# Gathering every embedding row of the later blocks in a recommender kernel, in place of a lookup by one-hot products

**Profiler page.** How to read it: one execution, slowest core, us unless ns; L and a number is a source line. 1 busy time by engine, 2 the same in 40 slices (tenths; PEclk the granted TensorE clock), 3 DMA queues, 4 the chain that set the end, 5 groups by cost and what they waited for, 6 DMA issues and landing times.

```text
span 412.3 us, 7414 instructions
## 1 busy us (share of the span) xinstructions
PE 376.5 (91%) x2864; PEld 316.5 (77%) x2864; DVE 271.5 (66%) x461; ACT 247.0 (60%) x396; POOL 238.9 (58%) x231
## 2 busy tenths in 40 slices
PE   0389877996999998999999999999999999999996
PEld 0377665885789986888889988888889888878894
DVE  3859996775665665785765666857676566654762
ACT  3356555635666577635776588627766687555542
POOL 6877777487477777287777774487777720000000
PEclk9879998998999999999999999999999999999999
DMA  8945667299666667398877767597886756586502
GB/s 230 283 128 152 199 200 226 76 312 267 188 206 182 195 205 218 99 288 240 256 250 193 211 185 223 156 266 240 255 254 180 225 165 205 205 252 204 172 29 99
DMA packets 33618, 83.68 MB, mean 203 GB/s; under 512 B 6640, under 2 KB 12976, under 8 KB 33072
## 3 DMA queue, kind: packets, MB, share of 16 engines
q1 hardware_dynamic: 26416, 75.86, 58.5%
q0 software_dynamic: 7168, 7.35, 9.3%
HBM read 74.90 MB, written 8.29 MB: 202 GB/s over the span
## 4 chain that ended last, share of the span: by engine, by line
PE 73%; POOL 13%; issue 5%; DMA 4%; DVE 2%; ACT 2%; SPq 1%; POOLq 0%
PE h1p L678 15%; PE h1p L680 15%; PE h1p L679 15%; POOL emb L427 13%; PE misc L747 4%; PE misc L671 4%; PE misc L673 3%; PE misc L672 3%; PE misc L680 3%; PE misc L678 3%; PE misc L679 3%; DMA emb<-tables_dram,idx 2%; PE misc L715 2%; PE misc L703 2%; DMA gc<-gram_scratch 1%
## 5 line engine op out<-in xcount | busy, mean ns | idle before, releaser
L427 POOL DMA_INDIRECT emb<-tables_dram,idx x224 | 238.1, 1063 | 93.1 <-issue 65.9
L563 DVE TENSOR_TENSOR wsplit<-wraw,wsplit 128x512 fp32r<-128x512 f32 (+1 forms) x224 | 144.5, 688 | 62.0 <-ACT wsplit L445 61.2
L445 ACT CAST wsplit<-wraw 128x1024 fp32r<-128x1024 f32 (+1 forms) x112 | 117.2, 1049 | 34.2 <-PE h1p L680 21.3
L678 PE MATMUL h1p<-wsplit,xhi 128*128 128x512 f32 x256 | 105.8, 413 | 0.0
L680 PE MATMUL h1p<-wsplit,xhi 128*128 128x512 f32 x256 | 102.3, 400 | 0.1
L679 PE MATMUL h1p<-wsplit,xlo 128*128 128x512 f32 x256 | 102.4, 400 | 0.0
L680 PEld LDWEIGHTS h1p<-wsplit,xhi 128*128 128x128 f32 x256 | 49.0, 191 | 12.0
L678 PEld LDWEIGHTS h1p<-wsplit,xhi 128*128 128x128 f32 x256 | 48.9, 191 | 10.6 <-issue 0.4
L457 ACT COPY z<-misc 64x256 f32<-64x256 f32 (+1 forms) x120 | 46.7, 389 | 16.7 <-DVE xlo L569 15.7
L679 PEld LDWEIGHTS h1p<-wsplit,xlo 128*128 128x128 f32 x256 | 49.0, 191 | 10.0
L671 PE MATMUL misc<-h1hi,wsplit 128*128 128x256 f32 x128 | 36.3, 284 | 0.7 <-issue 0.7
(11 more groups left out here) (48 smaller groups left out, 464.3 us busy)
## 6 DMA issues: line engine op xcount, KB each, us to landing
wraw<-w_dram SPq DMA_DIRECT2D x96, 512.0 KB, 4.2
wraw<-w_dram SPq DMA_DIRECT2D x16, 500.0 KB, 3.7
wraw<-tables_dram SPq DMA_DIRECT2D x8, 512.0 KB, 4.6
gram_scratch<-dg SPq DMA_DIRECT2D x4, 1024.0 KB, 5.1
out_dram<-res SPq DMA_DIRECT2D x16, 250.0 KB, 2.4
emb<-tables_dram,idx POOLq DMA_INDIRECT x224, 3.7
xb<-xt_dram SPq DMA_DIRECT2D x8, 256.0 KB, 5.2
gc<-gram_scratch SPq DMA_DIRECT2D x16, 64.0 KB, 4.0
```

The costliest lines, as they stand in the source:

```text
L427: nc.gpsimd.indirect_dma_start(emb[:, n % 2, k, t, f * D:(f + 1) * D], None, tables, bass.IndirectOffsetOnAxis(ap=idx[:, BT * n + t, 2 * k ...
L445: nc.scalar.copy(whi(u % RING, w), wraw[:, u % RAWS, 0:w]).then_inc(s_whi, 1)
L563: last = nc.vector.tensor_tensor(wlo(u % RING)[:, part], wraw[:, u % RAWS, part], whi(u % RING)[:, part].bitcast(fp32), ALU.subtract)
L678: nc.tensor.matmul(dst, hi, whi(slot)[:, cols], start=start, stop=False, skip_group_check=True)
```

**Starting point.**

- time, median of 3: 413.26 us
- time of the profiled execution: 414.1 us
- its span in the trace: 412.3 us
- granted TensorE clock, mean: 0.982
- TensorE busy: 376.5 us (91%)
- VectorE busy: 271.5 us (66%)
- ScalarE busy: 247.0 us (60%)
- GpSimd busy: 238.9 us (58%)
- gathers: 224, mean 1063 ns
- HBM read: 74.90 MB

**Task.**

```python
# B=1024 samples, F=32 features, V=1000 values, D=64; H1, H2, OUT = 1024, 512, 1000; all fp32
e = emb_tables[jnp.arange(F)[None, :], x]              # (B, 32, 64)
gram = jnp.einsum('bid,bjd->bij', e, e)
iu, ju = jnp.triu_indices(F, k=1)
cross = gram[:, iu, ju]                                # (B, 496)
h = jnp.concatenate([e.reshape(B, F * D), cross], axis=1)
h = jax.nn.relu(h @ W1 + b1)
h = jax.nn.relu(h @ W2 + b2)
return jax.nn.sigmoid(h @ W3 + b3)
```

**Change tried.** All 16 tiles of blocks 1 to 3 are gathered; the lookups of tile 15, their compares and their table loads are left out for these blocks. The first block keeps its five lookups. The steps of a later block then begin with tile 0 instead of tile 15, the second pair (`tr`, n, 1) is transposed one step sooner and ahead of two of the transposed results, and `move` stands one step sooner after `rest`. GpSimd no longer waits at chosen steps (`released_by` goes): the gathers of a pair into a buffer wait only for the transposes that read it last, in the wait's new form those of the same pair one block earlier. The rows of the pair products are converted in two halves of two tiles, and the first pair step waits for the first half alone.

```diff
--- before.py
+++ after.py
@@ -9,8 +9,9 @@
 BLOCKS = B // NB
 BT = NB // P
 KT = F * D // P
-GT = 15
-LOOKED_UP = ((11, 12, 13, 14, 15),) + ((15,),) * (BLOCKS - 1)
+GT = 16
+LOOKED_UP = ((11, 12, 13, 14, 15),) + ((),) * (BLOCKS - 1)
+FIRST = tuple(tiles[0] if tiles else 0 for tiles in LOOKED_UP)
 GATHERED = tuple(KT - len(tiles) for tiles in LOOKED_UP)
 VC = 8
 QB = NB // 4
@@ -70,50 +71,47 @@
         yield from emb(0, 4)
 
     def later_block(n):
-        yield from emb(n, 15)
+        yield from emb(n, 0)
         yield ("th", n - 1, 0)
-        yield ("th", n - 1, 1)
-        yield from emb(n, 0)
-        yield ("th", n - 1, 2)
         yield ("tr", n, 1)
         yield from emb(n, 1)
+        yield ("th", n - 1, 1)
+        yield ("th", n - 1, 2)
+        yield from emb(n, 2)
         yield ("th", n - 1, 3)
         yield from l2(n - 1, 0)
         yield ("tr", n, 2)
-        yield from emb(n, 2)
+        yield from emb(n, 3)
         yield from l2(n - 1, 1)
-        yield from emb(n, 3)
+        yield from emb(n, 4)
         yield from l2(n - 1, 2)
         yield ("tr", n, 3)
-        yield from emb(n, 4)
+        yield from emb(n, 5)
         yield from l2(n - 1, 3)
         yield ("tr", n, 4)
-        yield from emb(n, 5)
+        yield from emb(n, 6)
         yield from l3(n - 1, 0)
         yield ("tr", n, 5)
-        yield from emb(n, 6)
+        yield from emb(n, 7)
         yield ("tr", n, 6)
         yield from l3(n - 1, 1)
         yield ("tr", n, 7)
-        yield from emb(n, 7, 8)
+        yield from emb(n, 8, 9)
 
     def products(n):
         more = n + 1 < BLOCKS
         yield ("gram", n)
-        yield from emb(n, 5 if n == 0 else 9)
+        yield from emb(n, 5 if n == 0 else 10)
         yield ("rest", n)
-        yield from emb(n, 6 if n == 0 else 10)
-        if more:
-            yield ("ones", n + 1, 0, 0, VC)
-        yield from emb(n, *((7, 8) if n == 0 else (11, 12)))
+        yield from emb(n, 6 if n == 0 else 11)
+        yield from emb(n, 7 if n == 0 else 12)
         yield ("move", n)
+        yield from emb(n, 8 if n == 0 else 13)
         yield from l3(n - 1, 2)
-        yield from emb(n, *((9, 10) if n == 0 else (13,)))
+        yield from emb(n, *((9, 10) if n == 0 else (14,)))
         yield ("pairs", n)
-        if more:
-            yield ("look", n + 1, 15)
         if n > 0:
-            yield from emb(n, 14)
+            yield from emb(n, 15)
         if more:
             yield ("tr", n + 1, 0)
         for k in range(CROSS):
@@ -136,18 +134,6 @@
         yield from l2(BLOCKS - 1, k)
     for k in range(4):
         yield from l3(BLOCKS - 1, k)
-
-
-def released_by(n, m):
-
-    if n == 0 or (n, m) == (1, 0):
-        return None
-    if m == 0:
-        return ("l2", n - 2, 3)
-    done = (("gram", 0), ("emb", 0, 9), ("pair", 0, 1), ("emb", 1, 15), ("emb", 1, 1), ("l2", 0, 1), ("l2", 0, 2)) if n == 1 else \
-        (("gram", n - 1), ("emb", n - 1, 11), ("emb", n - 1, 14), ("pair", n - 1, 3), ("emb", n, 1), ("l2", n - 1, 1),
-         ("l2", n - 1, 2))
-    return done[m - 1]
 
 
 def recsys_kernel(nc, x, xt, tables, w1, w2, b2, w3, b3, ident_in, out):
@@ -381,7 +367,7 @@
                 if kind == "move":
                     sp.wait_ge(s_gdw, 16 * (n + 1))
                     if n > 0:
-                        sp.wait_ge(s_gclo, n)
+                        sp.wait_ge(s_gclo, 2 * n)
                     else:
                         sp.wait_ge(s_gcones, 1)
                     for kk in range(4):
@@ -411,19 +397,13 @@
             gathers = [(n, k, t, f) for n in range(BLOCKS) for k in range(GATHERED[n])
                        for t in range(BT) for f in range(2)]
             for g, (n, k, t, f) in enumerate(gathers):
-                if (k % 2, t, f) == (0, 0, 0) and released_by(n, k // 2) is not None:
-                    done = released_by(n, k // 2)
-                    if done[0] == "gram":
-                        pool.wait_ge(s_gram, GROUPS * (done[1] + 1))
-                    else:
-                        pool.wait_ge(s_used, used_after(*done))
                 m = k // 2
                 if g == 0:
                     pool.wait_ge(s_idx, 1)
                 if (n, k, t, f) == (1, 0, 0, 0):
                     pool.wait_ge(s_idx, 2)
-                if n >= 2 and (k % 2, t, f) == (0, 0, 0) and ("tr", n - 2, m) in TR:
-                    pool.wait_ge(s_t, TR["tr", n - 2, m] + 1)
+                if n >= 2 and (k % 2, t, f) == (0, 0, 0):
+                    pool.wait_ge(s_t, TR["tr", n - 1, m] + 1)
                 nc.gpsimd.indirect_dma_start(
                     emb[:, n % 2, k, t, f * D:(f + 1) * D], None, tables,
                     bass.IndirectOffsetOnAxis(ap=idx[:, BT * n + t, 2 * k + f:2 * k + f + 1], axis=0),
@@ -476,8 +456,10 @@
                 act.wait_ge(s_gc, 128 * (n + 1))
                 if n > 0:
                     act.wait_ge(s_used, used_after("pair", n - 1, CROSS - 1))
-                nc.scalar.copy(gchi[:].rearrange("p s (t c q) -> p (s t) c q", t=BT, c=4),
-                               gc[:].rearrange("p c s (t q) -> p (s t) c q", t=BT)).then_inc(s_gchi, 1)
+                for i in range(2):
+                    nc.scalar.copy(gchi[:, two_tiles(i), :].rearrange("p s (t c q) -> p (s t) c q", t=BT, c=4),
+                                   gc[:, :, two_tiles(i), :].rearrange("p c s (t q) -> p (s t) c q",
+                                                                       t=BT)).then_inc(s_gchi, 1)
 
             def h1_out(n):
 
@@ -588,11 +570,13 @@
                     last.then_inc(s_dgv, 1)
 
             def pairs_lo(n):
-                dve.wait_ge(s_gchi, n + 1)
-                nc.vector.tensor_tensor(gclo[:].rearrange("p s (t c q) -> p (s t) c q", t=BT, c=4),
-                                        gc[:].rearrange("p c s (t q) -> p (s t) c q", t=BT),
-                                        gchi[:].bitcast(fp32).rearrange("p s (t c q) -> p (s t) c q", t=BT, c=4),
-                                        ALU.subtract).then_inc(s_gclo, 1)
+                for i in range(2):
+                    dve.wait_ge(s_gchi, 2 * n + i + 1)
+                    nc.vector.tensor_tensor(gclo[:, two_tiles(i), :].rearrange("p s (t c q) -> p (s t) c q", t=BT, c=4),
+                                            gc[:, :, two_tiles(i), :].rearrange("p c s (t q) -> p (s t) c q", t=BT),
+                                            gchi[:, two_tiles(i), :].bitcast(fp32).rearrange(
+                                                "p s (t c q) -> p (s t) c q", t=BT, c=4),
+                                            ALU.subtract).then_inc(s_gclo, 1)
 
             def split(full, hi, lo, j, full_at, hi_sem, hi_at, lo_sem):
 
@@ -756,9 +740,9 @@
                         pe.wait_ge(s_xlo, READY["tr", n, k // 2] + 1)
                     hi, lo = xhi[:, k, :], xlo[:, k, :]
                 else:
-                    pe.wait_ge(s_gclo, n + 1)
+                    pe.wait_ge(s_gclo, 2 * n + k // 2 + 1)
                     hi, lo = gchi[:, k, :], gclo[:, k, :]
-                first, final = (kind, k) == ("emb", LOOKED_UP[n][0]), (kind, k) == ("pair", CROSS - 1)
+                first, final = (kind, k) == ("emb", FIRST[n]), (kind, k) == ("pair", CROSS - 1)
                 for half in range(2):
                     for t in range(BT):
                         b = 2 * half + t
```

**Forecast.** TensorE, 91% busy, was taken to bound the kernel where the change acts, with gathers deciding in the second block. Gains of 3.2 + 3.8 less 0.7 and 0.5 gave 5.8 us, so 407.4 us, range 404.6 to 410.8.

**Outcome.** Faster: a run takes 1.5% less time than it did.

The kernel after takes 406.93 us (median of ten runs, 405.58 to 408.48), against 412.94 us for the kernel before on the same occasions (411.42 to 415.85). The ratio is 0.985, with a 95% interval from 0.982 to 0.988: faster by about 6.0 us. The predicted time was 407.4 us.

What follows compares the result with a forecast made beforehand.

Steps and rivals of the forecast that it cites:

- The first lookup goes, and the wait for the pair rows is mostly gone with it, so TensorE comes about 5 us earlier: Second block: without the first lookup and most of the 3.70 us pair-row wait, TensorE reaches the last gather's transposes 5 us earlier.
- The reason given for a shorter chain: First pair step: no compares ahead of the dg copies and the first half converted alone, so the 3.70 us wait mostly goes.
- The last gather of the second block lands at about 155.3 us and TensorE is there first, so the stage is worth 3.2 us: Second block: the last gather lands 3.2 us sooner and TensorE waits for it, so the gain is 3.2 us, not 5.6.
- Taking the pauses away: Second block: GpSimd's pauses of 4.48 and 4.37 us shrink to 0.3; the queue runs 8.2 us ahead, more gathers take 5.0 back.
- Two lookups go at full price, 3.8 us, against 0.7 us for transposes and 0.5 us for the bank: Behind the second block's stage: two lookups save 3.8 us; six transposes cost 0.7, the third transposed result's earlier bank need 0.5.
- The warned-of way to a slower kernel: Second and third block: twelve more gathers fall behind TensorE, with waits and lowered clock, about 416 us; chance of slower 0.05.

**Why the prediction was right in size, and wrong in how the time came.**

The time moved as forecast (407.4 us predicted, 406.93 measured, 412.94 before; 5.8 us of gain forecast, 6.0 measured). Its reasons held only in part, and the main cause is not the one that the sum was built on.

**The main cause is the shorter trip of the pair rows in the first block.** TensorE waits there for the gram values to come back from HBM and be split. Fetched one step sooner and converted in halves, with everything else as before, they let the kernel run in 407.73 us; from the first gram product to the end its trace is 4.69 us shorter than that of before, out of the 6.04 us that the whole change has. It works in two ways: the first pair step comes 2.4 us sooner after the gram product (25.18 us against 27.59), and since TensorE now waits 1.29 us instead of 3.70, its granted clock stays at 1.00 in the next 4 us, where it was 0.61 before (17 products instead of 11, about 1.4 us). Before, the fetch stood behind a weight load that waited for VectorE, and VectorE was busy with compares for 3.23 us, so it was issued 1.6 us after the store had landed. With the two parts it is issued 0.02 us after the landing, though the compares still run, and the rows arrive 1.45 us sooner; the halves bring the other 0.96 us. With the conversion made whole again in the changed kernel, 0.97 us came back at this place (the time rose by 2.7 us, more than this place explains). All of this is read from one trace of each kernel, and the two parts were not run one without the other.

**"The first lookup goes, and the wait for the pair rows is mostly gone with it, so TensorE comes about 5 us earlier": this step failed.** The wait stayed at 3.40 us, against 3.70. The reason given for a shorter chain was that no compares stand ahead of the copies of the gram product; but in the trace of before they start at 84.2 us, after the store's issue at 82.38 us, and what they delayed was the fetch. The stretch from the gram product to the pair step is set by the chain of copies, store (4.91 us), fetch (3.25 us of issue, 6.39 us to land) and conversion (1.35 us), not by TensorE's work. So the lookup of 1.91 us was taken out of time that TensorE would have waited anyway. It can even cost: behind the long wait the clock stood at 0.58. With this one lookup put back, the stretch kept its length (25.32 against 25.29 us), the wait was 1.51 us, the clock stayed at 1.00, and the second gram product came 1.71 us sooner. That kernel also has four gathers fewer in the second block. In the changed kernel the last gather lands about 151.7 us, so of the 1.4 us that the clock took, about 1.1 us would, as an estimate from these times, have become a wait for that gather; no run separates the two. Nor does every wait without a lookup cost clock: with GpSimd's pauses kept it was 2.95 us, and the clock stayed at 1.00. The prediction counted the shorter chain and the removed lookup as gains of one engine; they are two paths that meet at one wait, and only the later one counts.

**"The last gather of the second block lands at about 155.3 us and TensorE is there first, so the stage is worth 3.2 us": right number, wrong route.** The stage from the first gram product to the second did shrink by 3.27 us. But no transposes in it wait for a gather. The gathers were sized about right: counted from the first gram product, the last one is issued 3.25 us sooner than before (77.70 against 80.95 us) and lands about 3.7 us sooner. What was wrong is TensorE's path: it arrives at these transposes 2.1 us sooner (82.09 against 84.23 us), not 5, because of the wait above, and so comes 0.3 us after the last gather has landed. The gain of the stage is these 2.1 us and the wait of 1.29 us for the gather that is gone, less 0.16 us between the transposes and the second gram product, where two more transposes stand. That a path put 2.9 us wrong left the number standing is luck: the two paths ended almost together.

**Taking the pauses away was rightly seen as needed.** With the pauses kept and 64 gathers a block, TensorE waited 6.67 us for the last gather of the second block, ran behind it at a clock of 0.50, and the kernel took 419.29 us. In the changed kernel no gather waits for TensorE, though the wait that is left names transposes of one block earlier, where the buffer was last read two blocks earlier. Without the swap, taking the pauses away is worth 1.5 us (411.48 us).

**"Two lookups go at full price, 3.8 us, against 0.7 us for transposes and 0.5 us for the bank": the price was about right, the cost was too low.** The 0.7 us are the price of all six transposes, of which only four fall behind the second gram product (0.44 us). Against the kernel that keeps the lookups and has all the rest, the stretches with the second and third lookup are 2.02 and 1.53 us shorter, 3.55 together. The stretches of transposed results and layers that follow are 64.43 us instead of 63.70, twice 0.73 us: 0.22 us for two more transposes, a wait of 0.31 us for the bank of the second pair, and 0.2 us in the new order that wasn't traced further. With the 1.88 us that the swap loses in the first two stretches and 0.64 us that it gains behind the last gram product (not traced further), it nets 0.85 us. The medians are 407.24 us with the lookups kept and 406.93 without, 0.3 us apart and within the noise, so times alone don't show that the swap gains at all. Counted against the kernel before, the stretches behind the second gram product gave 2.77 us, where the sum had 2.6.

The warned-of way to a slower kernel, gathers that fall behind in the third block, did not come: TensorE waits for no gather there.

On the clock, this case's rows show a product of 512 columns starting every 0.43 us behind the long waits and every 0.235 us otherwise. The Trainium skill's page "TensorE: Matmul & The Clock Gate", section "Wait — 56ns, not 53.3ns?", gives for 512 columns 426.7 ns at 1.2 GHz, with which the trace agrees, and 215.7 ns at 2.4 GHz, where this trace is at about 235 ns; here the measurement decides. Section "What's actually happening" of the same page calls the throttled state the default and says that "activity releases the throttle"; the rows fit this, with the clock lower behind the waits of 3.40 us and 3.70 us of these two kernels, and back at 1.00 once TensorE had worked on (after the change from about 99.3 us of the trace).

**What to carry to other kernels.**

Work of the bounding engine that stands ahead of a wait for another chain is free up to the length of the wait: before a removal is priced at its duration, look at which path ends last at the next meeting point. Work moved ahead of such a wait can even gain time, because TensorE can come out of a long wait at a lower clock; and a chain through HBM that ends in a wait is where a fraction of a microsecond of issue order and a split conversion pay twice. When a gain rests on one path being the later one, look how far behind it the other ends: here it was 0.3 us. A change of several parts should be cut into them even when its total is as forecast: here, by the traces, the part in the title added 0.85 us, and two small ones beside it brought 4.69.

**What the runs showed of the hardware.**

- At the first pair step, the clock behind a wait was either 1.00 or between 0.50 and 0.61, with nothing in between. Waits of 1.21, 1.29, 1.51 and 2.95 us left it at 1.00 in the next 4 us, and waits of 3.33, 3.40, 3.70 and 4.81 us at 0.57, 0.58, 0.61 and 0.50. So a little more wait came with 1.4 us more behind it. Length alone doesn't decide it at other places: ahead of the first gram product, a wait of 1.96 us that came 5 us behind one of 1.09 us was followed by 0.66, and one of 2.75 us in another kernel by 1.00. Eight executions don't say what decides it.
- A gather of 128 rows takes GpSimd 0.94 to 0.95 us and 0.30 us to the next one, at best; over the 64 of the second block the mean was 1.33 us. Slow gathers go with the lookups of the later blocks: each kernel that keeps all three has three gathers of 2.8 to 3.6 us, at 87.87, 179.26 and 269.52 us of the trace of before, the kernel with one lookup has one (2.80 us at 86.12 us), and behind the first gram product the three kernels without have none. Each of them overlaps the splits that VectorE does right behind the compares. Which operation holds the gather up wasn't isolated.

```profile
87.37 1.28 DVE L563 TENSOR_TENSOR wsplit<-wraw,wsplit 128x512 fp32r<-128x512 f32 x2
87.87 2.80 POOL L427 DMA_INDIRECT emb<-tables_dram,idx  x1 [0.30 <-issue]
```

- Gathers that ran on through the store and fetch of the gram values did not slow them visibly: with the pauses taken away alone, the stretch was 27.42 us, against 27.59.
